# The high part of the turned heads, copied by DVE in place of ACT, in a two-layer transformer block kernel

**Trace summary.** The page is one execution under the profiler, slowest core; times in us unless marked ns, Lnnn a source line. Parts: engine busy times, 40 slices in busy tenths (PEclk is TensorE's granted clock), DMA queues, the critical chain, the costliest instruction groups (busy, mean ns, idle before and its releaser), DMA issues.

```text
span 1539.1 us, 43884 instructions
## 1 busy us (share of the span) xinstructions
PE 1397.4 (91%) x17120; PEld 1241.9 (81%) x17120; DVE 1031.0 (67%) x2023; ACT 1070.0 (70%) x2074; POOL 954.0 (62%) x1430
## 2 busy tenths in 40 slices
PE   5889999999999999998898989989899898998977
PEld 4768879797988879797686877879788797887956
DVE  4556676767666676766676767766677666767652
ACT  4467867777787867777675776757777576776735
POOL 4254656565554656566678586776868768677631
PEclk9999999999999999999999999999999899999978
DMA  6210100101020100111012000000000000000000
GB/s 203 77 51 6 55 16 31 43 17 57 10 63 7 40 31 31 43 40 37 27 39 70 12 19 19 12 29 12 32 9 22 16 15 29 9 22 2 2 15 15
DMA packets 34251, 49.34 MB, mean 32 GB/s; under 512 B 3488, under 2 KB 24928, under 8 KB 34048
## 3 DMA queue, kind: packets, MB, share of 16 engines
q1 hardware_dynamic: 33760, 46.01, 9.2%
q10 hardware_dynamic: 288, 0.52, 0.1%
HBM read 38.08 MB, written 8.45 MB: 30 GB/s over the span
## 4 chain that ended last, share of the span: by engine, by line
PE 34%; POOL 10%; DVE 4%; issue 3%; ACT 3%; POOLq 0%; DVEq 0%; ACTq 0%
PE score_t L673 4%; PE score L652 4%; PE p_mix L707 3%; PE p_unit L548 3%; PE p_unit L549 2%; PE p_unit L550 2%; DVE neg_max L1088 2%; POOL side L1370 2%; PE p_out L548 2%; PE p_out L550 2%; PE p_out L549 2%; POOL q_t L1373 1%; POOL q_t L1367 1%; ACT probs_t L959 1%; PE p_mix L577 1%
## 5 line engine op out<-in xcount | busy, mean ns | idle before, releaser
L1088 DVE TENSOR_REDUCE neg_max<-score 128x8 f32<-128x1024 f32 x239 | 291.9, 1221 | 97.1 <-PE score L652 86.6
L652 PE MATMUL score<-k_t,q_t 32*128 32x256 f32 x1912 | 271.1, 400 | 58.5 <-POOL q_t L1373 17.1
L673 PE MATMUL score_t<-q_less,k_t 32*128 32x128 f32 x3824 | 288.9, 291 | 13.4 <-ACT probs_t L959 10.1
L673 PEld LDWEIGHTS score_t<-q_less,k_t 32*128 32x128 f32 x3824 | 242.6, 193 | 25.8 <-issue 17.7
L652 PEld LDWEIGHTS score<-k_t,q_t 32*128 32x128 f32 x1912 | 175.1, 187 | 100.4 <-DVE neg_max L1088 46.5
L959 ACT ACTIVATE probs_t<-score_t 128x1024 f32<-128x1024 f32 x175 | 179.3, 1025 | 107.1 <-PE score_t L673 79.2
L1141 DVE TENSOR_TENSOR hid_lo<-hid,hid_hi 128x256 fp32r<-128x256 f32 x256 | 147.2, 580 | 119.9 <-ACT hid L944 117.5
L1308 POOL TENSOR_TENSOR head_blocks<-mix_blocks,rden 128x256 f32<-128x256 f32 x128 | 79.6, 622 | 185.1 <-DVE rden L1111 185.1
L873 ACT ACTIVATE xt<-p_mix,mod_now 128x128 f32<-128x128 f32 x384 | 154.3, 455 | 34.3 <-PE p_mix L577 32.2
L1320 POOL TENSOR_TENSOR xt_lo<-xt,xt_hi 128x256 fp32r<-128x256 f32 x128 | 95.5, 746 | 113.8 <-ACT xt_hi L878 112.7
L548 PE MATMUL p_out<-w_hi,hid_lo 128*128 128x256 f32 x512 | 151.2, 295 | 0.0
(11 more groups left out here) (160 smaller groups left out, 4431.5 us busy)
## 6 DMA issues: line engine op xcount, KB each, us to landing
ctxt<-in_ctxT SPq DMA_DIRECT2D x16, 512.0 KB, 3.6
side<-gates SPq DMA_DIRECT2D x15, 512.0 KB, 4.7
x_new<-in_x SPq DMA_DIRECT2D x32, 128.0 KB, 2.0
x_mid<-xs SPq DMA_DIRECT2D x8, 512.0 KB, 3.3
x_new<-x_mid SPq DMA_DIRECT2D x32, 128.0 KB, 2.0
out<-xs SPq DMA_DIRECT2D x8, 512.0 KB, 2.9
k_t<-in_L_f_wT SPq DMA_DIRECT2D x2, 1024.0 KB, 5.6
probs_t<-in_L_xcond_fc_w SPq DMA_DIRECT2D x1, 1024.0 KB, 9.4
```

Source lines behind the costliest of these rows:

```text
L652: mm = pe.matmul(score_banks(group, s, b, h)[:, r % 2, t * 2 * N:(t + 1) * 2 * N].rearrange("p (e n) -> p e n", e=2), q_t[s][rows(r), t, t ...
L673: mm = pe.matmul(turned_banks(group, s, b, h)[:, r % 2, x * N:(x + 1) * N], k_t[s][rows(r), t, e, tokens], q_less[rows(r), j % 2, t, e, :] ...
L1088: dve.tensor_reduce(by_half[:, 2 * h:2 * h + 2, 0:CT, :], score_banks(group, s, b, h)[:].rearrange("p r (t e n) -> p r t e n", t=CT, e=2), ...
```

**Starting point.**

| what | value |
|---|---|
| time, median of 3 runs (lowest, highest) | 1545.42 us (1536.43, 1545.74) |
| profiled execution: its time, its span | 1540.95 us, 1539.1 us |
| TensorE matmul busy | 1397.4 us (91%) |
| DVE busy | 1031.0 us (67%), 2023 instructions |
| ACT busy | 1070.0 us (70%), 2074 instructions |
| GpSimd (POOL) busy | 954.0 us (62%), 1430 instructions |
| mean granted TensorE clock | 0.965 of full speed |

**Task.**

```python
xn = _adaln(x, noise_emb, ln1_w, ln1_b)
q, k, v = jnp.split(xn @ qkv_w.T, 3, axis=-1)
sa = _attn(_rope(q), _rope(k), v) @ sa_out_w.T      # softmax(q k^T * scale) v, by head
x = x + sa
xn = _adaln(x, noise_emb, ln2_w, ln2_b)
ca = _attn(_rope(xn @ q_w.T), _rope(context @ k_w.T), context @ v_w.T) @ ca_out_w.T
x = x + ca
xn = _adaln(x, noise_emb, ln3_w, ln3_b)
x = x + (gelu(xn @ ffn_w1.T + ffn_b1) @ ffn_w2.T + ffn_b2)
```

**Patch.** The copy of heads_t to heads_hi leaves ACT's list. DVE now makes it directly behind the transpose that wrote heads_t, after a wait until the previous projection has read heads_hi and a wait for its own transpose.

```diff
@@ ACT
-            def high_heads(group, j):
-                act.wait_ge(heads_moved, group * 8 + j + 1)
-                if not (group == 0 and j == 0):
-                    act.wait_ge(projected, group * 8 + j)
-                act.copy(heads_hi[:], heads_t[:]).then_inc(heads_hi_made, 1)
-
@@ ACT, body
-                    for group, step in live(t):
-                        for s, b in batch_at(step, AT_HIGH):
-                            high_heads(group, 4 * s + b)
@@ DVE, turn_heads
                 dve.transpose(heads_t[:].rearrange("p t n -> p (t n)"), head_blocks[:]).then_inc(heads_moved, 1)
+                if not (group == 0 and j == 0):
+                    dve.wait_ge(projected, group * 8 + j)
+                dve.wait_ge(heads_moved, group * 8 + j + 1)
+                dve.tensor_copy(heads_hi[:], heads_t[:]).then_inc(heads_hi_made, 1)
```

**Outcome.** Change in run time: +0.52%.

The kernel became slower by about 8 us: its median is 1548.33 us, that of the kernel before beside it 1542.42 us, 15 runs each, and the ratio is 1.0052 with a 95% interval of 1.0033 to 1.0071 (5 to 11 us); the medians themselves lie 5.9 us apart. The forecast was 1543 us and no change; the time lies in the stated range, but the move is real and was not forecast. The profiled execution was the slowest of its 15 (1557.6 us), and 4.5 us of its longer span lie ahead of the first turning of heads, where the change has done nothing yet; so totals of its span are not compared here, only waits and lengths.

What follows compares the result with a forecast made beforehand. TensorE was taken to bound the kernel; 12 us lost at the row maximum, minus 6 and 5 us gained, gave about +1 us on about 1542 us: 1543 us, range 1526 to 1562 us.

Steps and rivals of the forecast that it cites:

- What bounds the kernel: Whole kernel: TensorE, busy 1397.4 of 1539.1 us; work shifted between other engines matters only where TensorE waits for one.
- The length of the copy: DVE's 128 new copies of 128x256: 0.3 to 0.4 us each, say 0.35, 45 us of added work.
- The loss at the row maximum: DVE's copy ahead of the row maximum delays half of TensorE's 68 weight-load waits by 0.35 us: 12 us lost.
- The gains that were to cancel it: TensorE's waits: 6 us back at projections for heads_lo, 5 us for probs_t through ACT's earlier exponentials.

**Why the prediction was wrong.**

**The main cause.** The kernel is 5 to 11 us slower because the copy of 128x256 from SBUF to SBUF on DVE was held up by GpSimd's operations. Alone it takes 0.294 us, but 80 of 128 began while GpSimd was working, and 33 took 0.8 to 1.9 us. DVE's list is in order, so statistics, keys, row maximum and less-maximum moved back with it, and TensorE waited longer for the row maximum (26.4 us against 14.8) and for q_less (12.0 against 5.3, its weight loads). With the copy written as a maximum over a last dimension of one, at the same place on the same engine, all 128 took 0.42 us, both waits were back (16.6 and 4.9 us), and the loss was gone: 1538.28 us, 0.36% less than before the change. Part of that is a higher granted clock; between runs of like clock this kernel lies within 2 us of the one before the change and 4 to 7 us below the changed one.

**What bounds the kernel: right, but for the place of its idle time.** The forecast said that a shift of work pays or costs only where TensorE waits for one of the other engines. DVE gained 71 us of work and ACT lost 40, and the time moved by 8. It also put most of TensorE's idle time down to the ramp at both ends. Of 142 us before the change, 52 lie in the first 150 and the last 89 us; the rest lies between, where such a shift can be felt.

**The length of the copy: wrong.** The forecast took one copy of 128x512 at 0.421 us and estimated 0.3 to 0.4 us, 45 us in all. The mean was 0.635 us, 81.3 us in all. That lone copy ran at 8.8 us, when GpSimd had nothing under way, so it showed the length without company. The same view of the kernel before (DVE's groups by form: count, busy us, mean ns, idle us before) has two groups of far smaller copies that take longer:

```profile
L1155 DVE COPY mod_now<-mod 128x16 f32<-128x16 f32 x48 | 26.7, 556 | 0.0
...
L1163 DVE COPY mask_now<-mask_all 128x4 f32<-128x4 f32 x8 | 5.6, 700 | 0.0
```

The 48 copies of 128x16 run from 0.164 to 1.257 us; 31 of them took over 0.5 us, each the rest of a GpSimd operation plus 0.03 to 0.04 us. So the stretching stood in the trace before the change, and the forecast didn't ask what GpSimd did at the time of a copy.

**The loss at the row maximum: right in size by luck, for the wrong reason.** 12 us were forecast from half of 68 waits at 0.35 us each; TensorE's weight loads waited 12.5 us longer. But by the list of steps a row maximum stands in only three of the eight steps of a group that have a copy, not in all; few waits grew, and those by up to a microsecond, as in the step of layer 1 where a copy of 0.84 us made TensorE wait 0.94 us. In the trace up to layer 1's first heads the wait for the row maximum didn't grow (matmuls 8.0 us against 7.9). q_less, which follows in the same list, wasn't in the sum.

**The gains that were to cancel it: this step failed.** The forecast set 11 us against the loss: 6 us of projections that waited for the split heads, 5 us of exponentials. After the change those projections still waited 4.6 of 6.1 us, and TensorE's waits for exponentials fell from 18.1 to 16.1 us. With the copy taken from ACT and given to no engine, the kernel took 1541.36 us, 0.19% less than before (0.41% less to 0.04% more): relief of ACT, with the wait for the high part gone as well, is worth some 3 us at the most likely, and perhaps nothing.

**What stays open.** A copy on DVE beside the one kept on ACT made the kernel 0.23% slower (0.07% to 0.39%), 3.6 us, with nearly as many stretched copies. That and the relief of 2.9 us give +0.7 us, and the change measured +8 us (5 to 11). Most of this gap goes with the granted clock of the runs compared: at 0.964 the kernel before took 1540.3 us, the kernel with the added copy 1546.9 us and the changed kernel 1545.8 us (4, 3 and 5 runs), so there the stretched copies alone cost as much as the change. What sets the clock isn't shown.

In the profiled runs a difference remains in layer 0, where the granted clock was full: its groups lie 87.25 us apart before, 87.41 with the added copy and 87.79 with the change. There the changed kernel alone has one more wait in each group, 0.36 us of TensorE's weight load for normalised rows; just ahead of it GpSimd's low part takes 1.00 to 1.02 us, which in the other kernels took about 0.73. Why it does so was not tested. That a late high part is dear elsewhere is shown: with the copy moved behind DVE's row maximum the kernel took 1586.63 us, as GpSimd waited 104.1 us for it ahead of the layer norm. But after the change itself GpSimd waited less for the high part than before (19.2 us against 41.0).

**What to carry to other kernels.**

When work moves to DVE, ask the trace what GpSimd does at that moment, and read minimum, median and maximum of the new instruction and of its like already in the trace, not their means: a copy from SBUF to SBUF can last as long as the GpSimd operation that it meets, and an engine whose list is in order hands that on to everything behind it. Where the two must run beside each other, a slightly longer instruction of constant length (here 0.42 us in place of 0.294) can be the faster one. Before an engine is relieved to gain time, look whether the slow one waits for it: 98 us of ACT's copies and blocking were worth some 3 us at the most likely. And before a few microseconds are put down to an edit, compare runs of like granted clock.

**What the runs showed of the hardware.**

- A DVE copy of 128x256 from fp32 to fp32r, SBUF to SBUF, took 0.294 us with GpSimd idle; with more than 0.14 us of a GpSimd operation left it took the rest of that operation plus 0.15 us, up to 1.901 us behind an operation of 2.4 us.
- Copies of 128x16 in the kernel before took 0.164 us with GpSimd idle and up to 1.257 us beside it, where 31 of 48 took the rest of the GpSimd operation plus 0.03 to 0.04 us.
- The same conversion as a maximum over a last dimension of one took 0.419 to 0.425 us in all 128 cases, with GpSimd at work beside 80 of them.
